# An attention kernel on eight cores: the maxima one product earlier, and half of POOL's share back on VectorE

## The chip, the cores and the metric

One Trainium2 chip, all eight NeuronCores, one image of the batch on each; the cores exchange nothing. The time of a run is the device time of the slowest core in microseconds (us). TensorE is PE, VectorE DVE, ScalarE ACT, GpSimd POOL, and SP is the queue that issues most DMAs.

## The reference

```python
t = einsum('bchw,oc->bohw', x, Wt) + bt       # x: (8, 192, 64, 64), 3 * 96 channels out
Q, V, K = t[:, :96], t[:, 96:192], t[:, 192:] # each (8, 96, 4096)
score = einsum('bcq,bck->bqk', Q, K) / sqrt(96)
index = softmax(score, axis=1)                # over the queries q, for each key k
out = einsum('bcq,bqk->bck', V, index)
y = einsum('bchw,oc->bohw', out, Wd) + bd + x
```

A core does one image: 4096 queries against 4096 keys, 96 channels wide. All is float32, and the kernel keeps close to that by splitting each operand in two float16 parts, a high and a low half.

## The kernel before, in words

The keys are taken in eight chunks of 512. A tile is 128 queries by 512 keys, one PSUM bank of scores. A chunk is a pass of 32 tiles; the first chunk is split over three short passes (numbers 0 to 2), and the passes 3 to 9 handle the other seven chunks. The change touches the passes 3 to 9, and those with maxima (3 to 8) most. There a pass goes in eight rounds of four tiles, numbered 0 to 7.

For each tile four engines work in turn:

- PE makes the scores: two long products over 128 rows (`full_scores`, L766 and L768) and one over 34 rows, the third (`third_scores`, L779). The thirds of a round's four tiles stand together, in pairs on the two halves of the array.
- ScalarE takes the exponential twice (`exponentials`): once to float16, `p_hi` (L1062), once in full float32 (L1070). The full one goes back into the score bank, or, for a tile whose low half POOL takes, into SBUF (`p_full`, listed as `x_stage`).
- The low half `p_lo`, full minus high, is made by DVE from the score bank (`lo_exponentials`, L1278) or by POOL from SBUF (`pool_lo`, L560), for the tiles in the list `POOL_LO`. POOL cannot be given a PSUM bank here, so its tiles need that copy.
- PE adds both halves times V into two accumulator banks (`add_pv`, 16 products, L814), one round later.

Beside that runs the search for the next pass's maxima. For each of its 32 products of a pass (`max_product`, L667), PE fills one of two banks `m_bank`, and DVE reduces it to a maximum per key (`take_max`, L1163); four products belong to a round. The two banks are used in turn, so a product waits for the maximum of two uses before. The turn of the attention (`turn_att`, round 3) and the two projections (`project`, rounds 4 and 5) take a use of these banks each; DVE frees those with `turned_att_lo` and `add_x`. At the end of round 6, DVE joins the maxima (`join_max`, `split_max`), and two DMAs carry them into the operands of the next pass.

A round's four score banks are `s_bank` 0 to 2 and `y_bank`. PE may write the next round's tile into a bank when the tile before has left it:

```python
def wait_s_free(eng, g):
    if g in POOL_LO:
        eng.wait_ge(p_done, g + 1)
    else:
        eng.wait_ge(p_lo_done, g + 1 - sum(h <= g for h in POOL_LO))
```

So a bank of a POOL tile is free once ScalarE has done its full exponential, that of another tile once DVE has its low half. PE waits for the banks of the first two tiles ahead of their long products, and for those of the third and fourth tile together, ahead of the first third of the round (L936 to L942). In pass 9 the fourth tile of every second round has another bank, `m_bank` 1.

Each engine takes its instructions strictly in the order of its own list, written out in the loop over rounds; semaphores hold the engines together. All orders are by hand: no scheduler moves anything.

Of the kernel before, what the change touches and what calls it, by code (L numbers as in the profile page):

```python
# [28 lines left out]
CHUNK = 512  # L29


def attention_conv_kernel(nc, x, x_parts, w_parts, wd, identity, out):
# [14 lines left out]
    HALF = CHUNK // 2  # L47
# [20 lines left out]
    FOUR = 4  # L68
# [98 lines left out]
    POOL_LO += [g for g in range(BASE[FIRST], TILES - 1) if (g - BASE[FIRST]) % FOUR == FOUR - 1]  # L167
# [5 lines left out]
    with ctx:  # L173
# [345 lines left out]
        def _(pool):  # L519
# [37 lines left out]
            def pool_lo(g):  # L557
                n = POOL_LO.index(g)
                pool.wait_ge(p_done, g + 1)
                nc.gpsimd.tensor_tensor(p_lo[:, g % P_RING, :], p_full[:, n % 2, :], p_hi[:, g % P_RING, :],  # L560
                                        ALU.subtract).then_inc(pool_lo_done, 1)
# [46 lines left out]
            for c in range(CHUNKS - 1):  # L608
                lo_tiles = [g for g in POOL_LO if BASE[c + FIRST] <= g < BASE[c + FIRST + 1]]
# [44 lines left out]
        def _(pe):  # L654
# [105 lines left out]
            def full_scores(g, dst, begin, end, start, stop):  # L760

                p = PASS_OF[g]
                c = p - FIRST + 1
                t = g - BASE[p]
                q = slice(t * P, (t + 1) * P)
                nc.tensor.matmul(dst, q_lo[:, q], k_hi[:, pass_cols(p).start + begin:pass_cols(p).start + end],  # L766
                                 start=start, stop=False)
                last = nc.tensor.matmul(dst, q_hi[:, q], k_lo[:, c * CHUNK + begin:c * CHUNK + end], start=False,  # L768
                                        stop=stop)
                if stop:  # L770
                    last.then_inc(s_made if g < TILES - 1 else end_s_made, 1)
# [153 lines left out]
            for p in range(FIRST, LAST_PASS + 1):  # L925
                for b in range(FOURS):
# [6 lines left out]
                    for g in (g0, g0 + 1):  # L933
                        wait_later_s_free(pe, g)
                        full_scores(g, s_of(g)[:, :], 0, CHUNK, True, False)
                    wait_later_s_free(pe, g0 + 2)  # L936
# [13 lines left out]
                    for n in range(FOUR):  # L950
                        for g in sums[n:n + 1]:
                            add_pv(g)
                        for of, i in due[n:n + 1][:FOUR - 1 - n]:
                            max_product(of, i)
                        if n == 0:
                            if ends:
                                for a in END_ORDER:
                                    full_scores(g0 + 3, end_s_bank[a][:, 0:HALF], a * HALF, (a + 1) * HALF, False, True)
                            full_scores(g0 + 2, s_of(g0 + 2)[:, :], 0, CHUNK, False, True)
                            if not ends:  # L960
                                full_scores(g0 + 3, s_of(g0 + 3)[:, :], 0, CHUNK, False, True)
# [4 lines left out]
                    for of, i in due[FOUR - 1:]:  # L966
                        max_product(of, i)
            for g in range(TILES - FOUR, TILES - 1):
                add_pv(g)
# [188 lines left out]
        def _(dve):  # L1158
# [176 lines left out]
            for p in range(FIRST, LAST_PASS + 1):  # L1335
                for b in range(FOURS):
# [4 lines left out]
                    lo_exponentials(g0)  # L1341
                    lo_exponentials(g0 + 1)
                    if b == (2 if p == FIRST else 1):
                        invert(p - FIRST)
                    for of, n in due[1:2]:
                        take_max(of, n)
                    lo_exponentials(g0 + 2)
                    if b == 0:
                        acc_to_sbuf(p - 1)
# [4 lines left out]
                    for of, n in due[2:3]:  # L1354
                        take_max(of, n)
                    if b in PROJECT_FOURS:
                        add_x(p - FIRST, PROJECT_FOURS.index(b))
                    for of, n in due[3:]:
                        take_max(of, n)
# [65 lines left out]
```

## Time and profile before

| | |
|---|---|
| median of 3 runs | 433.86 us (433.74 to 434.35) |
| profiled execution | 434.4 us |
| its span, slowest core (6) | 432.8 us; all cores 430.7 to 432.8 |
| PE, DVE, ACT, POOL busy in it | 408.7, 332.6, 313.7, 127.3 us |
| granted TensorE clock, mean of the cores | 0.994 to 1.000 of full speed |

A span runs from the first to the last instruction of a core. Busy times add up the listed durations; a matmul's listed duration includes its way through the array, so starts are closer together than durations say, and the same holds for DVE. All steps in this document are therefore taken from start to start.

### The profile page before, as it was taken

The page shows a single profiled execution, that of the slowest core. Times are in us where ns is not written, and L with a number is a line of the kernel's source. Part 1 is how long each engine was busy: PE and PEld are TensorE (multiplying, and loading weights), DVE is VectorE, ACT ScalarE, POOL GpSimd, SP SyncE. Part 2 cuts the span into 40 slices and gives each one's busy share as a digit, 9 for nine tenths or more (in the row PEclk, how much of TensorE's full clock was granted, in tenths as well). Part 3 has the DMA queues.
Part 4 walks back from the last instruction along what each step waited for, and adds up shares of the span by engine and source line. Part 5 has one row for each costly group of instructions (what it writes and reads, how often), then busy time and mean ns, then how long its engine had stood idle before and what let it go on. Part 6 is the DMA issues. An engine that isn't in the chain of part 4 may idle for free.

```text
span 432.8 us, 10775 instructions; the slowest of 8 cores (430.7 to 432.8 us)
## 1 busy us (share of the span) xinstructions
PE 408.7 (94%) x3368; PEld 254.3 (59%) x3368; DVE 332.6 (77%) x570; ACT 313.7 (72%) x619; POOL 127.3 (29%) x124
## 2 busy tenths in 40 slices
PE   8999899998999999999999999999999999989995
PEld 7654556664665565656655666566565565555664
DVE  5959889987877888788878887788878887844555
ACT  4866688787876777767766777577676776678883
POOL 5523745410444332122221231223211222124220
PEclk9999999999999999999999999999999999989999
DMA  7701020000000020002000200011000200020021
GB/s 189 246 17 38 3 73 30 14 0 16 2 2 1 14 76 2 2 0 87 2 2 2 69 18 2 2 32 57 1 2 2 87 2 0 2 75 2 15 61 36
DMA packets 11217, 13.87 MB, mean 32 GB/s; under 512 B 3961, under 2 KB 5977, under 8 KB 11165
## 3 DMA queue, kind: packets, MB, share of 16 engines
q1 hardware_dynamic: 10977, 13.01, 10.7%
q8 instruction: 30, 0.49, 0.5%
q10 hardware_dynamic: 188, 0.19, 0.2%
q14 instruction: 22, 0.18, 0.1%
HBM read 7.81 MB, written 3.15 MB: 25 GB/s over the span
## 4 chain that ended last, share of the span: by engine, by line
PE 72%; DVE 14%; issue 7%; ACT 3%; DMA 3%; SPq 1%; DVEq 0%; ACTq 0%
PE acc_bank L814 25%; PE m_bank L667 12%; PE s_bank L766 8%; PE s_bank L768 8%; PE s_bank L779 7%; DVE part_max L1163 7%; DVE p_lo L1278 5%; PE y_bank L768 2%; PE y_bank L766 2%; DMA x_stage<-x_parts 2%; PE s_bank L757 1%; PE s_bank L801 1%; PE s_bank L758 1%; ACT s_bank L1070 1%; DVE x_part_max L1191 1%
## 5 line engine op out<-in xcount | busy, mean ns | idle before, releaser
L1163 DVE TENSOR_REDUCE part_max<-m_bank 128x1 f32<-128x512 f32 x256 | 171.2, 684 | 59.9 <-PE m_bank L667 59.2
L1062 ACT ACTIVATE p_hi<-s_bank 128x512 f16<-128x512 f32 x200 | 119.0, 595 | 94.1 <-PE s_bank L779 82.4
L814 PE MATMUL acc_bank<-v_ops,p_hi 128*128 128x193 f16 x1024 | 158.4, 247 | 0.1
L814 PE MATMUL acc_bank<-v_ops,p_lo 128*128 128x97 f16 x1024 | 149.8, 208 | 0.0
L1278 DVE TENSOR_TENSOR p_lo<-s_bank,p_hi 128x512 f16<-128x512 f32 x192 | 127.3, 683 | 23.8 <-ACT s_bank L1070 23.7
L560 POOL TENSOR_TENSOR p_lo<-x_stage,p_hi 128x512 f16<-128x512 f32 x63 | 72.7, 1155 | 234.3 <-ACT x_stage L1070 190.3
L814 PEld LDWEIGHTS acc_bank<-v_ops,p_lo 128*128 128x128 f16 x1024 | 98.1, 98 | 29.2 <-issue 21.8
L1070 ACT ACTIVATE s_bank<-s_bank 128x512 f32<-128x512 f32 x192 | 115.1, 600 | 0.0
L814 PEld LDWEIGHTS acc_bank<-v_ops,p_hi 128*128 128x128 f16 x1024 | 100.4, 98 | 23.3 <-issue 3.9
L667 PE MATMUL m_bank<-q_hi,k_hi 96*128 96x512 f16 x256 | 97.3, 381 | 12.3 <-DVE part_max L1163 12.1
L766 PE MATMUL s_bank<-k_hi,q_lo 128*128 128x512 f16 x168 | 63.9, 381 | 1.9 <-DMA k_lo<-max_rows 1.6
L768 PE MATMUL s_bank<-k_lo,q_hi 128*128 128x512 f16 x168 | 63.7, 379 | 0.0
L667 PEld LDWEIGHTS m_bank<-q_hi,k_hi 96*128 96x128 f16 x256 | 28.8, 113 | 32.0 <-issue 26.6
L779 PE MATMUL s_bank<-v_all 34*128 34x512 f16 x168 | 33.7, 383 | 1.5 <-DVE p_lo L1278 0.8
L1062 ACT ACTIVATE p_hi<-y_bank 128x512 f16<-128x512 f32 x52 | 31.5, 606 | 0.6 <-PE acc_bank L814 0.6
L1070 ACT ACTIVATE x_stage<-y_bank 128x512 f32<-128x512 f32 x52 | 31.8, 611 | 0.0
L768 PEld LDWEIGHTS s_bank<-k_lo,q_hi 128*128 128x128 f16 x168 | 16.4, 98 | 13.2
L766 PEld LDWEIGHTS s_bank<-k_hi,q_lo 128*128 128x128 f16 x168 | 16.3, 97 | 12.1 <-issue 4.5
L779 PEld LDWEIGHTS s_bank<-v_all 34*128 34x128 f16 x168 | 6.3, 93 | 25.5 <-issue 25.5
L768 PE MATMUL y_bank<-k_lo,q_hi 128*128 128x512 f16 x52 | 19.9, 383 | 0.0
L766 PE MATMUL y_bank<-k_hi,q_lo 128*128 128x512 f16 x52 | 19.9, 383 | 0.0
L779 PE MATMUL y_bank<-v_all 34*128 34x512 f16 x52 | 19.6, 376 | 0.0
(183 smaller groups left out, 380.6 us busy)
## 6 DMA issues: line engine op xcount, KB each, us to landing
x_stage<-x_parts SPq DMA_DIRECT2D x16, 256.0 KB, 7.2
x_stage<-x SPq DMA_DIRECT2D x8, 384.0 KB, 3.7
y<-x_stage SPq DMA_DIRECT2D x14, 192.0 KB, 2.5
v_all<-q_hi SPq DMA_DIRECT2D x4, 136.0 KB
v_all<-k_hi SPq DMA_DIRECT2D x14, 34.0 KB
y<-x_stage SPq DMA_DIRECT2D x4, 96.0 KB, 1.8
q_lo<-q_hi SPq DMA_DIRECT2D x2, 128.0 KB
q_hi<-q_hi SPq DMA_DIRECT2D x2, 120.0 KB
```

The source lines that it names most:

```text
L560: nc.gpsimd.tensor_tensor(p_lo[:, g % P_RING, :], p_full[:, n % 2, :], p_hi[:, g % P_RING, :], ALU.subtract).then_inc(pool_lo_done, 1)
L667: nc.tensor.matmul(m_of("max", number)[:, :], k[:, kt, :], q_hi[0:L, cols(qb)], start=True, stop=True).then_inc(max_made, 1)
L757: nc.tensor.matmul(dst, q_hi[0:L, q], k_lo[0:L, cols(c)], start=True, stop=False)
L758: nc.tensor.matmul(dst, q_lo[0:L, q], k_hi[0:L, pass_cols(p)], start=False, stop=False)
L766: nc.tensor.matmul(dst, q_lo[:, q], k_hi[:, pass_cols(p).start + begin:pass_cols(p).start + end], start=start, stop=False)
L768: last = nc.tensor.matmul(dst, q_hi[:, q], k_lo[:, c * CHUNK + begin:c * CHUNK + end], start=False, stop=stop)
L779: last = nc.tensor.matmul(dst, q_third[rows, t * P:(t + 1) * P], k_third[rows, c * CHUNK + begin:c * CHUNK + end], start=start, stop=stop)
L814: last = nc.tensor.matmul(acc_bank[s // 2][:, a:a + width], parts[:, g % P_RING, k], v_ops[:, t, 0:width], start=(starts and s % 2 == 0 an ...
L1062: nc.scalar.activation(p_hi[:, g % P_RING, :], s, ACT.Exp, bias=P_SHIFT, scale=exp_scale)
L1070: nc.scalar.activation(full, s, ACT.Exp, bias=P_SHIFT, scale=exp_scale).then_inc(p_done, 1)
L1163: nc.vector.tensor_reduce(part_max[:, kt, qb:qb + 1], m_of("max", number)[:, :], axis=AX.X, op=ALU.max).then_inc(max_taken, 1)
L1278: nc.vector.tensor_tensor(p_lo[:, g % P_RING, :], s_of(g)[:, :], p_hi[:, g % P_RING, :], ALU.subtract).then_inc(p_lo_done, 1)
```

## The change

On PE, in a round that has four sums of the round before, the first of the four products for maxima stands behind the thirds and ahead of the first sum; the second between the long products of the third and fourth tile; the third behind the second sum; the fourth behind the third sum (and behind the turn or the projection) and ahead of the fourth sum. In round 0 of pass 3, which has two sums only, the order is written apart. On DVE, maxima and low halves alternate; the addition of `add_x` stands ahead of the last maximum, the copy of the old accumulators (`acc_to_sbuf`) at the end of round 0. POOL takes the fourth tile of rounds 0, 2, 4 and 6 only; the fourth tile of rounds 1, 3, 5 and 7 is DVE's, behind the last maximum.

```diff
     POOL_LO = list(range(BASE[1]))
-    POOL_LO += [g for g in range(BASE[FIRST], TILES - 1) if (g - BASE[FIRST]) % FOUR == FOUR - 1]
+    POOL_LO += [g for g in range(BASE[FIRST], TILES - 1) if (g - BASE[FIRST]) % (2 * FOUR) == FOUR - 1]
...
             def pool_lo(g):
+                if g not in POOL_LO:
+                    return
                 n = POOL_LO.index(g)
...
-                lo_tiles = [g for g in POOL_LO if BASE[c + FIRST] <= g < BASE[c + FIRST + 1]]
+                lo_tiles = range(BASE[c + FIRST] + FOUR - 1, min(BASE[c + FIRST + 1], TILES - 1), FOUR)
...
                     for g in (g0, g0 + 1):
                         wait_later_s_free(pe, g)
                         full_scores(g, s_of(g)[:, :], 0, CHUNK, True, False)
+                        if len(sums) < FOUR and g == g0:
+
+                            add_pv(sums[0])
+                            max_product(*due[0])
...
-                    for n in range(FOUR):
-                        for g in sums[n:n + 1]:
-                            add_pv(g)
-                        for of, i in due[n:n + 1][:FOUR - 1 - n]:
+
+                    if len(sums) == FOUR:
+                        for of, i in due[0:1]:
                             max_product(of, i)
-                        if n == 0:
-                            if ends:
-                                for a in END_ORDER:
-                                    full_scores(g0 + 3, end_s_bank[a][:, 0:HALF], a * HALF, (a + 1) * HALF, False, True)
-                            full_scores(g0 + 2, s_of(g0 + 2)[:, :], 0, CHUNK, False, True)
-                            if not ends:
-                                full_scores(g0 + 3, s_of(g0 + 3)[:, :], 0, CHUNK, False, True)
+                        add_pv(sums[0])
+                    if ends:
+                        for a in END_ORDER:
+                            full_scores(g0 + 3, end_s_bank[a][:, 0:HALF], a * HALF, (a + 1) * HALF, False, True)
+                    full_scores(g0 + 2, s_of(g0 + 2)[:, :], 0, CHUNK, False, True)
+                    for of, i in due[1:2]:
+                        max_product(of, i)
+                    if len(sums) < FOUR:
+                        add_pv(sums[1])
+                        max_product(*due[2])
+                    if not ends:
+                        full_scores(g0 + 3, s_of(g0 + 3)[:, :], 0, CHUNK, False, True)
+                    if len(sums) == FOUR:
+                        add_pv(sums[1])
+                        for of, i in due[2:3]:
+                            max_product(of, i)
+                        add_pv(sums[2])
                     if b == TURN_FOUR:
                         turn_att(p - FIRST)
                     if b in PROJECT_FOURS:
                         project(p - FIRST, PROJECT_FOURS.index(b))
-                    for of, i in due[FOUR - 1:]:
+                    for of, i in due[3:]:
                         max_product(of, i)
+                    if len(sums) == FOUR:
+                        add_pv(sums[3])
...
                     for of, n in due[0:1]:
                         take_max(of, n)
                     lo_exponentials(g0)
+                    for of, n in due[1:2]:
+                        take_max(of, n)
                     lo_exponentials(g0 + 1)
                     if b == (2 if p == FIRST else 1):
                         invert(p - FIRST)
-                    for of, n in due[1:2]:
+                    for of, n in due[2:3]:
                         take_max(of, n)
                     lo_exponentials(g0 + 2)
-                    if b == 0:
-                        acc_to_sbuf(p - 1)
+                    if b in PROJECT_FOURS:
+                        add_x(p - FIRST, PROJECT_FOURS.index(b))
+                    for of, n in due[3:]:
+                        take_max(of, n)
                     if g0 + FOUR == TILES:
                         last_lo_exponentials()
                     elif g0 + 3 not in POOL_LO:
                         lo_exponentials(g0 + 3)
-                    for of, n in due[2:3]:
-                        take_max(of, n)
-                    if b in PROJECT_FOURS:
-                        add_x(p - FIRST, PROJECT_FOURS.index(b))
-                    for of, n in due[3:]:
-                        take_max(of, n)
+                    if b == 0:
+                        acc_to_sbuf(p - 1)
```

First place: PE in a round of a middle pass, from the thirds (`v_all`) on, before the change. `m_bank` is a product for a maximum, `acc_bank` a product of a sum, `s_bank` and `y_bank` behind the thirds are the long products of the third and fourth tile.

```order
L779 MATMUL s_bank<-v_all 128x512 x3
L779 MATMUL y_bank<-v_all 128x512
L814 MATMUL acc_bank<-v_ops,p_lo 128x97
L814 MATMUL acc_bank<-v_ops,p_hi 128x193
...
L667 MATMUL m_bank<-q_hi,k_hi 128x512
L766 MATMUL s_bank<-k_hi,q_lo 128x512
L768 MATMUL s_bank<-k_lo,q_hi 128x512
L766 MATMUL y_bank<-k_hi,q_lo 128x512
L768 MATMUL y_bank<-k_lo,q_hi 128x512
```

The same stretch with the change:

```order
L781 MATMUL s_bank<-v_all 128x512 x3
L781 MATMUL y_bank<-v_all 128x512
L669 MATMUL m_bank<-q_hi,k_hi 128x512
L816 MATMUL acc_bank<-v_ops,p_lo 128x97
L816 MATMUL acc_bank<-v_ops,p_hi 128x193
...
L768 MATMUL s_bank<-k_hi,q_lo 128x512
L770 MATMUL s_bank<-k_lo,q_hi 128x512
L669 MATMUL m_bank<-q_hi,k_hi 128x512
L768 MATMUL y_bank<-k_hi,q_lo 128x512
L770 MATMUL y_bank<-k_lo,q_hi 128x512
```

The first product moved ahead of the first sum, the second in between the long products.

Second place: DVE in a plain odd round (round 1 of pass 3), whole, before the change. `part_max` is a maximum, `p_lo` a low half; the number is that of the bank.

```order
L1163 TENSOR_REDUCE part_max<-m_bank0 128x1
L1278 TENSOR_TENSOR p_lo<-s_bank2,p_hi 128x512
L1278 TENSOR_TENSOR p_lo<-s_bank0,p_hi 128x512
L1163 TENSOR_REDUCE part_max<-m_bank1 128x1
L1278 TENSOR_TENSOR p_lo<-s_bank1,p_hi 128x512
L1163 TENSOR_REDUCE part_max<-m_bank0 128x1
L1163 TENSOR_REDUCE part_max<-m_bank1 128x1
```

The same round with the change:

```order
L1180 TENSOR_REDUCE part_max<-m_bank0 128x1
L1295 TENSOR_TENSOR p_lo<-s_bank2,p_hi 128x512
L1180 TENSOR_REDUCE part_max<-m_bank1 128x1
L1295 TENSOR_TENSOR p_lo<-s_bank0,p_hi 128x512
L1180 TENSOR_REDUCE part_max<-m_bank0 128x1
L1295 TENSOR_TENSOR p_lo<-s_bank1,p_hi 128x512
L1180 TENSOR_REDUCE part_max<-m_bank1 128x1
L1295 TENSOR_TENSOR p_lo<-y_bank,p_hi 128x512
```

Seven instructions became eight, and the last is the low half of the tile in `y_bank`, which was POOL's.

Third place: DVE in round 5 of pass 3, with an addition of the projection (`x_stage`), before the change.

```order
L1163 TENSOR_REDUCE part_max<-m_bank0 128x1
L1278 TENSOR_TENSOR p_lo<-s_bank2,p_hi 128x512
L1278 TENSOR_TENSOR p_lo<-s_bank0,p_hi 128x512
L1163 TENSOR_REDUCE part_max<-m_bank1 128x1
L1278 TENSOR_TENSOR p_lo<-s_bank1,p_hi 128x512
L1163 TENSOR_REDUCE part_max<-m_bank0 128x1
L1273 TENSOR_TENSOR x_stage<-m_bank1,x_stage 96x512
L1163 TENSOR_REDUCE part_max<-m_bank0 128x1
```

With the change:

```order
L1180 TENSOR_REDUCE part_max<-m_bank0 128x1
L1295 TENSOR_TENSOR p_lo<-s_bank2,p_hi 128x512
L1180 TENSOR_REDUCE part_max<-m_bank1 128x1
L1295 TENSOR_TENSOR p_lo<-s_bank0,p_hi 128x512
L1180 TENSOR_REDUCE part_max<-m_bank0 128x1
L1295 TENSOR_TENSOR p_lo<-s_bank1,p_hi 128x512
L1290 TENSOR_TENSOR x_stage<-m_bank1,x_stage 96x512
L1180 TENSOR_REDUCE part_max<-m_bank0 128x1
L1295 TENSOR_TENSOR p_lo<-y_bank,p_hi 128x512
```

The third maximum stands ahead of the third low half now, and the addition and the fourth maximum ahead of the low half of `y_bank`.

## Rows read from the trace of the kernel before

**Rows 1.** The page, busy us (share of the span) and instructions of each engine.

```profile
PE 408.7 (94%) x3368; PEld 254.3 (59%) x3368; DVE 332.6 (77%) x570; ACT 313.7 (72%) x619; POOL 127.3 (29%) x124
```

**Rows 2.** Windows: length, busy of PE, PEld, DVE, ACT, POOL, granted clock, DMA.

```profile
101.03:149.06 48.03, 44.77 (x381) 26.63 (x379) 37.69 (x66) 36.23 (x72) 17.88 (x17) 1.00 0.02 4
149.06:336.17 187.11, 182.19 (x1577) 110.51 (x1577) 149.78 (x258) 134.65 (x265) 43.56 (x40) 1.00 0.08 21
336.17:383.40 47.23, 44.55 (x391) 27.29 (x391) 36.42 (x63) 33.67 (x67) 11.29 (x11) 1.00 0.08 23
```

**Rows 3.** Waits of PE from 101 to 378 us: total, times, longest.

```profile
PE m_bank L667 <- DVE part_max L1163: 8.0, 19, 0.9
```

**Rows 4.** Timeline, PE, round 0 of pass 8: start, us, line, operation.

```profile
336.17 0.38 PE L766 MATMUL s_bank<-k_hi,q_lo 128*128 128x512 f16 x1
...
337.12 0.60 PE L779 MATMUL s_bank<-v_all 34*128 34x512 f16 x3
...
337.66 0.22 PE L814 MATMUL acc_bank<-v_ops,p_lo 128*128 128x97 f16 x1
...
338.18 0.38 PE L667 MATMUL m_bank<-q_hi,k_hi 96*128 96x512 f16 x1
338.40 0.38 PE L766 MATMUL s_bank<-k_hi,q_lo 128*128 128x512 f16 x1
...
339.26 0.21 PE L814 MATMUL acc_bank<-v_ops,p_lo 128*128 128x97 f16 x1
```

**Rows 5.** Timeline, the same round, ACT and POOL.

```profile
338.16 0.59 ACT L1070 ACTIVATE s_bank<-s_bank 128x512 f32<-128x512 f32 x1
...
341.14 0.61 ACT L1070 ACTIVATE x_stage<-y_bank 128x512 f32<-128x512 f32 x1
...
341.90 1.16 POOL L560 TENSOR_TENSOR p_lo<-x_stage,p_hi 128x512 f16<-128x512 f32 x1 [4.42 <-ACT x_stage L1070]
```

**Rows 6.** Timeline, the same round, DVE.

```profile
338.67 0.69 DVE L1163 TENSOR_REDUCE part_max<-m_bank 128x1 f32<-128x512 f32 x1 [1.29 <-PE m_bank L667]
339.28 1.28 DVE L1278 TENSOR_TENSOR p_lo<-s_bank,p_hi 128x512 f16<-128x512 f32 x2
340.47 0.68 DVE L1163 TENSOR_REDUCE part_max<-m_bank 128x1 f32<-128x512 f32 x1
341.07 0.68 DVE L1278 TENSOR_TENSOR p_lo<-s_bank,p_hi 128x512 f16<-128x512 f32 x1
341.67 0.55 DVE L1252 COPY acc_sb<-acc_bank 128x386 f32<-128x386 f32 x1
```

**Rows 7.** Timeline, DVE and PE at the end of round 4 of pass 8.

```profile
364.33 0.68 DVE L1163 TENSOR_REDUCE part_max<-m_bank 128x1 f32<-128x512 f32 x1
364.98 0.69 DVE L1273 TENSOR_TENSOR x_stage<-m_bank,x_stage 96x512 f32<-96x512 f32 x1
365.64 0.69 DVE L1163 TENSOR_REDUCE part_max<-m_bank 128x1 f32<-128x512 f32 x1
...
365.15 0.38 PE L667 MATMUL m_bank<-q_hi,k_hi 96*128 96x512 f16 x1 [0.28 <-DVE part_max L1163]
```

**Rows 8.** Timeline: a low half behind its exponential (pass 9), thirds behind a low half (pass 3).

```profile
393.44 0.61 ACT L1070 ACTIVATE s_bank<-s_bank 128x512 f32<-128x512 f32 x1
...
394.15 0.69 DVE L1278 TENSOR_TENSOR p_lo<-s_bank,p_hi 128x512 f16<-128x512 f32 x1 [0.23 <-ACT s_bank L1070]
...
101.64 0.68 DVE L1278 TENSOR_TENSOR p_lo<-s_bank,p_hi 128x512 f16<-128x512 f32 x1
...
102.57 0.59 PE L779 MATMUL s_bank<-v_all 34*128 34x512 f16 x3 [0.52 <-DVE p_lo L1278]
```

**Rows 9.** The chain that ended last, and PE's timeline, ahead of pass 9.

```profile
378.02 0.69 DVE part_max L1163
...
383.40 0.38 PE L766 MATMUL s_bank<-k_hi,q_lo 128*128 128x512 f16 x1 [1.56 <-DMA k_lo<-max_rows]
```

**Rows 10.** Window behind that wait, columns as in rows 2.

```profile
383.40:390.00 6.60, 6.60 (x47) 4.08 (x48) 2.28 (x4) 4.46 (x9) 0.82 (x2) 0.74 0.32 99
```

## The prediction, made before the changed kernel ran

> **What bounds the kernel now.** I read the engine totals first: PE is busy 408.7 us of 432.8, DVE 332.6 (two groups of it, maxima and low halves), POOL 127.3 [rows 1]. An average does not say which wait ends last, so I cut the span next into the passes that the change touches. Passes 4 to 7 take 187.11 us, 46.78 each; pass 3 takes 48.03, pass 8 47.23 [rows 2]. In these 282 us PE waits for a maximum 19 times, 8.0 us in all [rows 3]. Then I walked one round (eight to a pass) in the timelines of PE, ScalarE and DVE, with T the start of the four short third products, the point where the round's score banks must all be free.
>
> PE, from T [rows 4]: the thirds take 0.54 (337.12 to 337.66), the sums of one tile 0.52 (to 338.18), one product for a maximum 0.22 (to 338.40), both long products of one tile 0.43 (338.40 to 339.26 for two tiles), and from the first long product of a round to its T it is 0.95 (336.17 to 337.12). A round of PE work alone is 0.54 + 4 x 0.52 + 4 x 0.22 + 2 x 0.43 + 0.95 = 5.31. Five of the eight rounds of a pass hold nothing else; the fourth (counted 3) adds the turn, those counted 4 and 5 a projection each. So 46.78 is already close to PE's own work there: what the change can win is about 2 us a pass (worked out under the first rival), most of it behind the turn and the projections, where the last product of the round waits for the third maximum. That wait can be read in a round with a projection: DVE starts the third maximum at 364.33, PE the last product 0.82 later, at 365.15, after 0.28 of idle time [rows 7].
>
> DVE [rows 6]: an instruction starts 0.60 after the one ahead of it (340.47 to 341.07; two in 338.67 to 339.28 to 340.47 by the same step), though it is listed with 0.68. A maximum starts 0.49 after its product (338.18 to 338.67). Seven instructions, 4.2 us, fit in a round; the fourth tile's score bank is freed by ScalarE's exponential, not by DVE, because POOL takes the low half from a copy in SBUF.
>
> **The change part by part.** *The order on PE* costs nothing by itself: the same products, one turn earlier. The first product of a round stands straight behind the thirds, at T+0.54. *The order on DVE* takes the wait of [rows 7] away: the third maximum starts before the third low half. *POOL's share*: every second round (1, 3, 5, 7) DVE has an eighth instruction, its last, and that one now frees the bank which PE waits for ahead of the next T. POOL loses 1.16 us of work there, but it was idle; that saves nothing. ScalarE's instructions stay, with another destination. SP's queue is as it was. The copy of the old sums moves to the end of round 0; in the walk below it starts at T+5.35 and lasts 0.55 [rows 6], while round 1 first needs it 0.76 after its own T, 5.31 + 0.76 = 6.07: hidden, by less than 0.2; if that cover is gone, the loss is the difference, once a pass.
>
> The walk of a plain odd round in the new order, from T:
> - first maximum 0.54 + 0.49 = 1.03.
> - ScalarE's second exponential of the first tile starts at 338.16, T+1.04, that of the fourth at 341.14, T+4.02 [rows 5]. A low half follows such a start by 0.71 (393.44 to 394.15) [rows 8]. So the first low half is at 1.75, not 1.63; the fourth could start at 4.73.
> - then 0.60 each: second maximum 2.35, low 2.95, third maximum 3.55, low 4.15, fourth maximum 4.75, and the low half of the fourth tile 5.35. The products are ahead of them all (by PE's steps the third product starts at 2.9, the fourth at 3.6).
> - from the start of a low half to the T that it held back: 101.64 to 102.57, 0.93 [rows 8]. Next T: 6.28.
>
> PE's own work would reach it at 5.31, so a plain odd round gets a stall of 0.97, and DVE cannot use it to get ahead, since its next maximum needs a product that stands behind that T. An even round has its last needed low half at 4.15, which lets T go at 5.08, under 5.31: PE sets it. The others: round 1 has the reciprocal too (0.1), 6.38. Round 3: the last product waits for the third maximum, 3.55 + 0.82 [rows 7] = 4.37; its maximum starts 0.49 later, the low half 0.60 after that, T 0.93 on: 6.39. Round 4 (even): the same product at 4.37, 0.22 + 0.52 + 0.95 behind it: 6.06. Round 5: an addition of 0.66 [rows 7] stands ahead of the fourth maximum: 6.94. Round 7: 6.28. The sum of a pass: 3 x 5.31 (rounds 0, 2, 6) + 6.38 + 6.39 + 6.06 + 6.94 + 6.28 = 47.98, against 46.78: +1.20.
>
> There are 23 such stalls: four in each of passes 3 to 7, three in pass 8, whose last round ends in a longer wait. Four passes: 4 x 47.98 - 187.11 = +4.8. Pass 8: rounds 0 to 5 as above, 36.39, with the 0.95 ahead of them 37.34, then from T of round 6 to the fourth maximum 4.75, and from there to the first long product of pass 9, as before, 378.02 to 383.40 = 5.38 [rows 9]: 47.47, against 47.23: +0.2. Pass 3 has the same four gates, and ScalarE works 36.2 us in it, against 33.7 in the others; what it now costs beyond 46.78, 1.25 us, either stays (+1.20) or goes under the new stalls (0). I take +0.8, nearer the first, since that work lies in even rounds mostly. Pass 9 has no maxima and another bank for the fourth tile of odd rounds, so no gate: 0.
>
> The clock: behind the wait ahead of pass 9 the granted clock was 0.74 over 6.6 us, and 1.00 in all six passes before [rows 2, 10]. PE was idle 1.56 us there [rows 9]; the new walk leaves about 1.2 (10.13 after T of round 6, less a round of 5.31, less 3.48 of PE's work in round 7 without maxima, less the 0.1 by which the listed idle is shorter than such a difference). That may spare the drop, between 0 and about 1.7 us (6.6 x 0.26). I take -0.4, nearer nothing, for the slowest core only counts and others are not far behind. The Trainium skill ("TensorE: Matmul & The Clock Gate", Part 1) says that idle time throws TensorE back to 1.2 GHz; taken on its own it would price the 23 new stalls as losses of clock too. The trace does not bear that out here: the idle times in passes 3 to 8 were up to 0.9 us long behind a maximum [rows 3], and the clock stayed at 1.00.
>
> Sum: 4.8 + 0.2 + 0.8 - 0.4 = +5.4 on a profiled execution of 434.4 (432.8 of span and 1.6 around it), 439.8. The median of the runs is 433.86, 0.54 below that execution; carried over, **439.3 us**.
>
> **The rivals.**
> *No gate (faster).* If the eighth instruction is not late, odd rounds run at PE's 5.31, rounds 3 to 5 at 6.06: 5 x 5.31 + 3 x 6.06 = 44.7, 2.1 less a pass, about 11 to 12 us in six: 422. It decides at the start of the last low half: it must be at 5.31 - 0.93 = T+4.38, not 5.35; the change breaks even when the stall is 5.4 / 23 = 0.23 shorter, near 0.74, that is, when the six steps from the first low half to the last shrink by 0.04 each. Would POOL's smaller share make DVE that much quicker? The steps that I use, 338.67 to 341.07, were taken while POOL was idle (its instruction of this round starts at 341.90, after 4.42 us of waiting [rows 5]), so nothing is there to gain. 0.09.
> *Half a gate.* The way from the thirds to the first product and from the last low half to T shorter than I read them by 0.23 together: stall near 0.74, within 0.2% of 433.86. 0.04.
> *The clock falls.* A stall of 1 us every 11.7 us could bring the granted clock down as ahead of pass 9 [rows 10]; at 1.7 us for each of even a third of the 23 stalls, 13 us: 453. Against it: 1.00 through passes 3 to 8, with a wait behind each turn. 0.05.
> *A full flush between DVE instructions.* If alternating maxima and low halves start 0.68 apart and not 0.60, the last low half comes 6 x 0.08 = 0.5 later, 11 us in 23 rounds, and even rounds lose 0.1 too: about 453. In the old order maxima and low halves stand next to each other as well, and 340.47 to 341.07 is 0.60. 0.02. The Trainium skill ("VectorE: DVE Perf Modes", The DRAIN you can't avoid) says the next operation does not start until the pipe is empty, which would give this rival's time; the trace, with starts closer than the listed durations, disagrees for these two.
>
> **How the numbers follow.** The forecast has 0.80. Faster by over 0.2% (about what a measurement tells from no change) is the first rival, 0.09; within 0.2% the second, 0.04; slower the rest, 0.87. For the forecast's own range: a step off by 0.1 in each of 23 odd rounds is 2.3 us, pass 3 0.8, the clock 1: 436.0 to 442.5, which with 0.80 holds what is asked.
>
> **What would show it.** In the new profile, PE's third products wait for DVE's low half, about 23 times, near 1 us each; DVE's list shows some 27 more low halves and POOL as many fewer; the waits for maxima in passes 3 to 8 shrink from 8.0 us to about 2 (0.3 behind each turn); even rounds run at 5.3, odd ones at 6.3 to 7. It is wrong if third products do not wait there, if odd and even rounds are alike, or if the granted clock falls below 1.00 between passes 3 and 8.

## The result: slower by 0.8%, and the profile after

The changed kernel takes 437.58 us (median of 4 runs, 436.71 to 438.00) against 433.86: ratio 1.0081, interval 1.0064 to 1.0098. The same file, run again beside the experiments, took 437.90 against 434.33, ratio 1.0085 (1.0071 to 1.0100). The forecast was 439.3, slower, with the range 436.0 to 442.5. Two runs (one of the kernel before, 484.71 us, and one of the kernel below without POOL's low halves, 478.19) had the cores of one die at a lower clock and enter no ratio.

The engines first, for the profiled execution (436.7 us, span 435.2), as in [rows 1]:

```profile
PE 403.7 (93%) x3368; PEld 253.2 (58%) x3368; DVE 349.4 (80%) x597; ACT 313.9 (72%) x619; POOL 96.3 (22%) x97
```

DVE has 27 instructions more and POOL 27 fewer, as forecast. Neither average says where the time is. The windows do, cut as in [rows 2] from the first long product of a pass to that of the next: pass 3, passes 4 to 7, pass 8, and a last one behind the start of pass 9 (length; busy of PE, PEld, DVE, ACT, POOL; granted clock; DMA share; GB/s):

```profile
101.56:149.10 47.54, 44.10 (x381) 26.72 (x379) 39.95 (x69) 35.87 (x72) 14.43 (x14) 1.00 0.02 4
149.10:339.02 189.92, 179.76 (x1580) 110.87 (x1577) 160.34 (x273) 134.88 (x265) 25.24 (x24) 1.00 0.08 21
339.02:386.76 47.74, 44.16 (x393) 27.29 (x391) 38.96 (x66) 34.00 (x67) 6.31 (x6) 1.00 0.08 23
386.76:393.00 6.24, 5.91 (x52) 3.28 (x52) 3.23 (x5) 4.47 (x9) 0.51 (x1) 1.00 0.35 105
```

Pass 3 is 0.49 shorter than before, passes 4 to 7 are 2.81 longer, pass 8 is 0.51 longer: +2.83 together. Ahead of pass 3 it is +0.53 (101.56 against 101.03), from the start of pass 9 to the end -0.96 (435.2 - 386.76 against 432.8 - 383.40); the span is 2.4 longer.

What PE waits for from 101 to 385 us (total, times, longest), beside [rows 3]:

```profile
PE s_bank L781 <- DVE p_lo L1295: 13.8, 24, 0.8
PE m_bank L669 <- DVE part_max L1180: 1.6, 7, 0.6
PE s_bank L781 <- ACT x_stage L1087: 0.4, 1, 0.4
```

The waits for a maximum went from 8.0 us to 1.6, and a wait that was hardly there took their place: thirds (L781) that wait for a low half of DVE, 24 times, 13.8 us. Of these, 23 are the gates that the forecast counted; the other, of 0.65 us, is on the third tile's bank, at the end of round 0 of pass 3. One round shows a gate: round 1 of pass 5 on DVE, with the PE rows for its thirds (203.56) and those of the two rounds behind it (209.78, 215.07), and POOL's next low half; start, us, engine, operation, and in brackets the idle time ahead and what ended it.

```profile
203.56 0.60 PE L781 MATMUL s_bank<-v_all 34*128 34x512 f16 x3
...
204.61 0.69 DVE L1180 TENSOR_REDUCE part_max<-m_bank 128x1 f32<-128x512 f32 x1 [0.48 <-PE m_bank L669]
205.29 0.69 DVE L1295 TENSOR_TENSOR p_lo<-s_bank,p_hi 128x512 f16<-128x512 f32 x1
205.90 0.68 DVE L1180 TENSOR_REDUCE part_max<-m_bank 128x1 f32<-128x512 f32 x1
...
208.36 0.68 DVE L1180 TENSOR_REDUCE part_max<-m_bank 128x1 f32<-128x512 f32 x1
208.95 0.68 DVE L1295 TENSOR_TENSOR p_lo<-y_bank,p_hi 128x512 f16<-128x512 f32 x1
...
209.78 0.59 PE L781 MATMUL s_bank<-v_all 34*128 34x512 f16 x3 [0.80 <-DVE p_lo L1295]
...
210.83 0.69 DVE L1180 TENSOR_REDUCE part_max<-m_bank 128x1 f32<-128x512 f32 x1 [1.20 <-PE m_bank L669]
...
214.53 1.16 POOL L562 TENSOR_TENSOR p_lo<-x_stage,p_hi 128x512 f16<-128x512 f32 x1 [6.23 <-ACT x_stage L1087]
...
215.07 0.60 PE L781 MATMUL s_bank<-v_all 34*128 34x512 f16 x3
```

DVE starts its last low half, on `y_bank`, 5.39 after the thirds; the next thirds start 0.83 behind it, after 0.80 of idle time on PE. Then DVE itself is idle for 1.20, since its next maximum needs a product that stands behind those thirds. The round is 6.22 long, the even round after it, whose fourth tile is POOL's, 5.29 (209.78 to 215.07). POOL stood idle for 6.23 us ahead of its one low half.

### The profile page after: what moved, and what is told of

It is laid out like the page before. It is cut to its first block, busy times and chain, and to the rows that moved or that the text cites. A ratio compares the mean times of both kernels' runs of the same rounds, so it can differ in the third digit from the quotient of the medians.

```text
span 435.2 us, 10748 instructions; the slowest of 8 cores (434.6 to 435.2 us)
## 1 busy us (share of the span) xinstructions
PE 403.7 (93%) x3368; PEld 253.2 (58%) x3368; DVE 349.4 (80%) x597; ACT 313.9 (72%) x619; POOL 96.3 (22%) x97
## 4 chain that ended last, share of the span: by engine, by line
PE 62%; DVE 16%; issue 11%; ACT 8%; DMA 1%; DVEq 0%; POOL 0%; ACTq 0%; SPq 0%; POOLq 0%
PE acc_bank L816 20%; PE m_bank L669 10%; DVE part_max L1180 8%; DVE p_lo L1295 7%; PE s_bank L781 7%; PE s_bank L768 5%; PE s_bank L770 5%; ACT s_bank L1087 4%; ACT p_hi L1079 2%; PE y_bank L768 2%; PE y_bank L770 2%; DMA x_stage<-x_parts 1%; PE s_bank L759 1%; PE s_bank L803 1%; PE s_bank L760 1%
## 5 line engine op out<-in xcount | busy, mean ns | idle before, releaser
L1180 DVE TENSOR_REDUCE part_max<-m_bank 128x1 f32<-128x512 f32 x256 | 173.3, 683 | 46.3 <-PE m_bank L669 45.1
L1295 DVE TENSOR_TENSOR p_lo<-s_bank,p_hi 128x512 f16<-128x512 f32 x192 | 131.5, 685 | 22.0 <-ACT s_bank L1087 21.9
L816 PEld LDWEIGHTS acc_bank<-v_ops,p_lo 128*128 128x128 f16 x1024 | 99.6, 98 | 12.7 <-issue 4.8
L669 PE MATMUL m_bank<-q_hi,k_hi 96*128 96x512 f16 x256 | 98.6, 386 | 6.1 <-DVE part_max L1180 5.7
L562 POOL TENSOR_TENSOR p_lo<-x_stage,p_hi 128x512 f16<-128x512 f32 x36 | 41.5, 1154 | 263.7 <-ACT x_stage L1087 185.7
L781 PE MATMUL s_bank<-v_all 34*128 34x512 f16 x168 | 33.3, 380 | 15.2 <-DVE p_lo L1295 14.6
L781 PEld LDWEIGHTS s_bank<-v_all 34*128 34x128 f16 x168 | 6.7, 93 | 40.1 <-issue 40.1
L781 PE MATMUL y_bank<-v_all 34*128 34x512 f16 x52 | 19.6, 376 | 0.0
L1087 ACT ACTIVATE x_stage<-y_bank 128x512 f32<-128x512 f32 x28 | 17.1, 610 | 0.0
```

The lines of the kernel that those rows point to most:

```text
L669: nc.tensor.matmul(m_of("max", number)[:, :], k[:, kt, :], q_hi[0:L, cols(qb)], start=True, stop=True).then_inc(max_made, 1)
L781: last = nc.tensor.matmul(dst, q_third[rows, t * P:(t + 1) * P], k_third[rows, c * CHUNK + begin:c * CHUNK + end], start=start, stop=stop)
L816: last = nc.tensor.matmul(acc_bank[s // 2][:, a:a + width], parts[:, g % P_RING, k], v_ops[:, t, 0:width], start=(starts and s % 2 == 0 an ...
L1087: nc.scalar.activation(full, s, ACT.Exp, bias=P_SHIFT, scale=exp_scale).then_inc(p_done, 1)
L1180: nc.vector.tensor_reduce(part_max[:, kt, qb:qb + 1], m_of("max", number)[:, :], axis=AX.X, op=ALU.max).then_inc(max_taken, 1)
L1295: nc.vector.tensor_tensor(p_lo[:, g % P_RING, :], s_of(g)[:, :], p_hi[:, g % P_RING, :], ALU.subtract).then_inc(p_lo_done, 1)
```

## The experiments

My theory was that DVE's eighth instruction in odd rounds holds the fourth tile's bank past the point where PE wants it, and that this alone turns a gain of the two new orders into a loss. The main rival was that it is DVE's load as such (27 more instructions of 0.68 on an engine that is 80% busy), whatever bank they hold; a second one, that the orders do not gain. Times are medians, ratios to the kernel before on the same chip. T is the start of a round's thirds, as in the prediction.

**The new orders, with POOL's old share.** One edit to the changed kernel:

```diff
-    POOL_LO += [... if (g - BASE[FIRST]) % (2 * FOUR) == FOUR - 1]
+    POOL_LO += [... if (g - BASE[FIRST]) % FOUR == FOUR - 1]
```

> The new orders on PE and DVE as they are, but POOL takes the low half of every fourth tile again. Theory (the fourth tile's bank, held until DVE's last low half, delays the thirds of the next round in every odd round; the new orders alone gain): plain rounds 5.3 us, rounds 3 to 5 6.05 each, no thirds waiting for DVE; a pass about 44.6 instead of the 47.5 measured with the whole change, so some 16 us less: 421 us. Rival A (the new orders themselves cost time, by low halves that come later): 435 or more. Rival B (odd rounds are long because DVE has too much work in all): between, near 430.

Measured: 422.22, ratio 0.9727 (0.9711 to 0.9744). Waits of PE, 101 to 372 us:

```profile
PE m_bank L669 <- DVE part_max L1180: 1.7, 6, 0.6
PE s_bank L781 <- DVE p_lo L1295: 0.7, 1, 0.7
```

The waits for maxima are as small as in the changed kernel, and those for low halves are gone but for one. From T to T it is 5.29 in most rounds and 6.05 behind the turn and the projections. So the orders are worth 11.9 us, and POOL's smaller share costs 15.4 on top of them. Once more beside later kernels:

> The new orders with POOL on every fourth tile, once more beside the next: 422.2 us.

It took 422.52, ratio 0.9725 (0.9711 to 0.9739).

**The same work on DVE, but not from the bank.** In odd rounds ScalarE writes the fourth tile's full exponential to SBUF, as it does for POOL's tiles, and DVE makes the low half from there. Ahead of that copy ScalarE waits until DVE or POOL is done with the tile that used the same place in SBUF before:

```diff
+    IN_SBUF = POOL_LO + [... if (g - BASE[FIRST]) % FOUR == FOUR - 1]
...
-            if g in POOL_LO:
+            if g in IN_SBUF:
                 eng.wait_ge(p_done, g + 1)
...
-                        act.wait_ge(pool_lo_done, n - 1)
+                        wait_p_lo(act, IN_SBUF[n - 2])
...
+                full = p_full[:, IN_SBUF.index(g) % 2, :] if g in IN_SBUF else s_of(g)[:, :]
-                nc.vector.tensor_tensor(p_lo[:, g % P_RING, :], s_of(g)[:, :], p_hi[:, g % P_RING, :],
+                nc.vector.tensor_tensor(p_lo[:, g % P_RING, :], full, p_hi[:, g % P_RING, :],
```

> The whole change, with one difference: the fourth tile of rounds 1, 3, 5, 7 keeps its full exponential in SBUF, as POOL's tiles have it, and DVE makes the low half from there. DVE has the same eight instructions in the same order; only the score bank is free once ScalarE is done. Theory (it is the bank that is held, not DVE's eighth instruction): as the run with POOL on every fourth tile, 421 us, provided that DVE's instruction from SBUF is not much longer than 0.7 us. Rival B (DVE's work is the bound in odd rounds): 437, as the whole change.

Measured: 425.23, ratio 0.9794 (0.9778 to 0.9811). DVE's last low half of a round, and the thirds, in one odd round:

```profile
250.37 0.68 DVE L1297 TENSOR_TENSOR p_lo<-x_stage,p_hi 128x512 f16<-128x512 f32 x1
...
250.39 0.60 PE L782 MATMUL s_bank<-v_all 34*128 34x512 f16 x3
```

DVE does as much as in the changed kernel, and the thirds start beside its low half, not 0.83 behind it. That takes away 12.4 of the 15.4 us: the held bank is the cost, not the load, and the main rival falls as the main cause. 3.0 us stay that I had not forecast. Half of them is round 4 of each pass, 6.29 from T to T where it was 6.05, six times: its first product, the one behind the turn, waits there for DVE's conversion of the turned tile.

```profile
PE m_bank L670 <- DVE att_lo L1284: 1.4, 6, 0.2
```

On the profiled cores, nothing else lies between the first thirds of pass 3 and the last of pass 9: 0.6 is ahead of them, where every engine's list is the same, and 0.9 behind them. The causes of these two are open.

**The low half ahead of the last maximum.** Nothing else moves:

```diff
+                    if g0 + FOUR == TILES:
+                        last_lo_exponentials()
+                    elif g0 + 3 not in POOL_LO:
+                        lo_exponentials(g0 + 3)
                     if b in PROJECT_FOURS:
                         add_x(p - FIRST, PROJECT_FOURS.index(b))
                     for of, n in due[3:]:
                         take_max(of, n)
-                    if g0 + FOUR == TILES:
-                        last_lo_exponentials()
-                    elif g0 + 3 not in POOL_LO:
-                        lo_exponentials(g0 + 3)
```

> The whole change, but the low half of the fourth tile stands ahead of the fourth maximum (and of the addition of the projection). Theory: it starts at T+4.75 instead of 5.35, the bank is free 0.6 earlier, so plain odd rounds take 5.6 instead of 6.16 and round 5 6.05 instead of 6.75; a pass 45.3 instead of 47.5, 424 us. Rival B (DVE's work is the bound): no change, 437.

Measured: 426.69, ratio 0.9831 (0.9811 to 0.9850).

```profile
240.49 0.69 DVE L1295 TENSOR_TENSOR p_lo<-y_bank,p_hi 128x512 f16<-128x512 f32 x1
...
241.33 0.59 PE L781 MATMUL s_bank<-v_all 34*128 34x512 f16 x3 [0.22 <-DVE p_lo L1295]
```

One step of DVE earlier, and a stall of 0.80 is one of 0.22: in passes 4 to 7, plain odd rounds take 5.57 to 5.63 where they took 6.16 to 6.22. This keeps POOL's small share and still beats the kernel before by 1.7%. It is 2.7 over what I expected, and on the profiled core about 1.5 of that lies in passes 3 to 8. Round 4 takes 6.18 (6.42 in pass 3) against 6.05 with POOL's old share. Its first product starts 0.82 behind DVE's conversion of the turned tile, and DVE comes to that conversion one low half later than with POOL's old share:

```profile
172.50 0.68 DVE L1283 TENSOR_TENSOR att_lo<-m_bank,att_hi 97x512 fp32r<-97x512 f32 x1
...
173.32 0.38 PE L669 MATMUL m_bank<-q_hi,k_hi 96*128 96x512 f16 x1
```

Round 5 takes 6.04, as expected, in four of the six passes, and 6.33 and 6.22 in passes 5 and 7, where it is longer in the changed kernel too.

**No low half on POOL from pass 3 on**, so that every round has the eighth instruction (the line of `POOL_LO +=` is left out):

> The whole change, and POOL takes no low half from pass 3 on: DVE has eight instructions in every round. Theory: the even rounds 0, 2 and 6 become as long as the odd ones, 6.16 instead of 5.29, and round 4 6.75 instead of 6.05: 3.3 us more in each of six passes, 457 us. If the loss is not the held bank but something that POOL's smaller share brings in all, it should grow by about the same 3.5 us that the first halving cost: 441.

The one run took 458.86, so it stands without an interval. Waits from 101 to 402 us, and windows in the columns of [rows 2]:

```profile
PE s_bank L780 <- DVE p_lo L1294: 31.7, 46, 1.7
```

```profile
100.00:115.00 15.00, 12.61 (x83) 6.82 (x81) 10.52 (x17) 9.52 (x19) 2.88 (x3) 0.81 0.03 9
115.00:130.00 15.00, 13.36 (x120) 8.64 (x118) 11.76 (x20) 10.87 (x22) 5.25 (x6) 0.96 0.00 1
130.00:400.00 270.00, 240.65 (x2095) 148.37 (x2093) 225.70 (x383) 179.75 (x353) 10.26 (x12) 1.00 0.07 19
```

The stalls double, 24 to 46, and the loss against 422.22 more than doubles: 15.4 with half of the rounds held, 36.6 with all. Some 3 us of that are the lower clock of the first 30 us, an estimate from the two windows (0.19 and 0.04 of 15 us each). From T to T, pass 4 takes 44.74 with no round held, 47.34 with half of them and 50.51 with all: 3.2 more a pass for the other half of the rounds, where 3.3 was expected. The clock fell behind one longer wait, in pass 3:

```profile
109.39 1.00 PE L780 MATMUL s_bank<-v_all 34*128 34x512 f16 x3 [1.74 <-DVE p_lo L1294]
```

Later, with a stall of 0.17 to 0.85 in every round, the granted clock stays at 1.00, the level of 2.4 GHz, for 270 us. So these stalls cost their own length and no clock.

**Each part alone**, on the kernel before: POOL's share; the order of PE's loop (its hunk of the diff); the order of DVE's loop (its hunk).

> The orders of before, only POOL's share halved. In the old order DVE's extra low half of an odd round stands behind the third low half and ahead of the third maximum. Theory: it starts at T+4.73 (behind ScalarE), so the bank delays plain odd rounds by 0.2 only, but the third maximum comes 0.6 or more later, and the last product of rounds 3 and 5 waits for it: 7.3 instead of 6.55 there; 1.8 us more a pass, 444 us. Rival (POOL's share costs nothing by itself, since DVE has idle time; only together with the new orders it does): 434 to 436.

> Only PE's new order; DVE's order and POOL's share as before. Theory: DVE still has the second maximum behind two low halves, at T+3.3, and the last product, which needs its bank, is now due at 3.6, so it waits until 4.16: plain rounds 5.85 instead of 5.4; rounds 3 to 5 wait for the third maximum at 4.5, 7.0 instead of 6.55: 3.7 us more a pass, 456 us. Rival (the earlier products are the gain, whatever DVE does): 425 to 430.

> Only DVE's new order; PE's order and POOL's share as before. Theory: the second maximum must wait for its product (T+2.66), which pushes the third low half to 4.95 and the next thirds to 5.88: plain rounds 5.9 instead of 5.4, rounds 3 to 5 6.35 instead of 6.55: 1.7 us more a pass, 444 us. Rival (alternating is the gain, whatever PE does): 425 to 430.

Measured: 445.68, ratio 1.0259 (1.0229 to 1.0288); 455.67, 1.0489 (1.0454 to 1.0524); 447.45, 1.0300 (1.0264 to 1.0335). What PE waits for, over the stretch from 101 to 395 us, the main line of each, and a second one of the last:

```profile
PE m_bank L669 <- DVE part_max L1165: 17.9, 20, 1.6
```

```profile
PE m_bank L667 <- DVE part_max L1178: 17.1, 40, 1.6
```

```profile
PE s_bank L779 <- DVE p_lo L1278: 16.3, 30, 0.7
PE acc_bank L814 <- DVE acc_sb L1252: 2.7, 6, 0.5
```

Every part loses by itself. POOL's share alone puts the eighth instruction ahead of the third maximum, on which PE's last product waits (8.0 us of such waits in [rows 3], 17.9 here). With PE's order alone the early products want their maxima early, and DVE takes them late. With DVE's order alone its maxima wait for products that PE does late, and the low halves behind them hold the banks. The first two came out within 1.7 us of the expectation. The third is 3.4 over it, and 2.7 of that is its second line, which I had not seen: in the old order of PE the first sum of round 1 stands straight behind the thirds, and waits there for the copy of the old sums, now at the end of round 0 (round 1 takes 6.44, not 5.9). Together, PE's and DVE's orders gain 12 us: the alternation needs the early products, and the early products need the alternation.

**Why the step from low half to T was 0.83, not 0.93.** PE waits ahead of the thirds for the third tile's bank and then for the fourth's. In [rows 8] it was the third tile's low half that came last, in the changed kernel it is the fourth's, behind which no second wait stands. So the two waits change places, and nothing else:

```diff
-                    wait_later_s_free(pe, g0 + 2)
                     if ends:
                         ...
                     else:
                         wait_later_s_free(pe, g0 + 3)
+                    wait_later_s_free(pe, g0 + 2)
```

> The changed kernel with one edit: ahead of the thirds, PE waits for the bank of the fourth tile first and for that of the third tile second; before it was the other way. In the traces so far thirds start 0.93 after the start of a third tile's low half that they waited for, and 0.83 after that of a fourth tile. Theory (the wait that stands last is the quicker one, and a second wait behind it costs 0.1): now the fourth tile's step is 0.93, each of 23 odd rounds 0.1 longer, 2.3 us more than the changed kernel, 439.9. Rival (the step belongs to the bank or the tile, not to the place of the wait): 0.83 as before, no change, 437.6.

> The changed kernel once more, beside the next ones on the same chip: 437.6 us, thirds that wait for the low half of the fourth tile start 0.83 behind its start.

Measured: 440.41, ratio 1.0135 (1.0119 to 1.0151), against 437.90 for the changed kernel beside it: +2.5. First the changed kernel, where in one round of pass 3 the third tile's low half is the late one:

```profile
107.39 0.68 DVE L1295 TENSOR_TENSOR p_lo<-s_bank,p_hi 128x512 f16<-128x512 f32 x1
...
108.31 0.59 PE L781 MATMUL s_bank<-v_all 34*128 34x512 f16 x3 [0.65 <-DVE p_lo L1295]
```

Then the kernel with the waits swapped: the same round, and round 1 of pass 5.

```profile
108.42 0.68 DVE L1295 TENSOR_TENSOR p_lo<-s_bank,p_hi 128x512 f16<-128x512 f32 x1
...
109.24 0.59 PE L781 MATMUL s_bank<-v_all 34*128 34x512 f16 x3 [0.55 <-DVE p_lo L1295]
...
211.09 0.68 DVE L1295 TENSOR_TENSOR p_lo<-y_bank,p_hi 128x512 f16<-128x512 f32 x1
...
212.01 0.39 PE L781 MATMUL s_bank<-v_all 34*128 34x512 f16 x2 [0.85 <-DVE p_lo L1295]
```

The two steps have changed places with the waits: 0.92 and 0.83 for third and fourth tile before the swap (107.39 to 108.31; 208.95 to 209.78), 0.82 and 0.92 after it. The tile does not matter; a wait with another one behind it costs 0.10 more. In 23 rounds that is 2.3 of the 2.5 us. In round 7 the step of the kernel with the waits swapped is 0.97 to 1.09, for which I have no cause.

**One step further.** In the kernel with the new orders and POOL's old share, PE waits for a maximum behind the turn (round 3). There the last sum goes ahead of the last product:

```diff
+                    if b == TURN_FOUR:
+                        add_pv(sums[3])
                     for of, i in due[3:]:
                         max_product(of, i)
-                    if len(sums) == FOUR:
+                    if len(sums) == FOUR and b != TURN_FOUR:
                         add_pv(sums[3])
```

> As the one ahead of it, but in round 3 the fourth sum stands ahead of the last product, in the 0.65 us that PE waits there for the third maximum. Theory: the sum (0.52) fills that wait, the product starts at 4.6 instead of 4.37, the next thirds at 5.75 instead of 6.05: 0.3 less in each of six passes, 420.4. Rival (something else is late in that round, the fourth maximum or the turn): no change, 422.2.

Measured: 421.01, ratio 0.9698 (0.9684 to 0.9711), against 422.52 without the edit on that chip: 1.5 us, and the fastest of all.

```profile
PE m_bank L669 <- DVE part_max L1182: 0.6, 1, 0.6
```

Of the six waits of before (1.7 us), the five behind a turn are gone, from 101 to 370 us; the one left was always in round 0 of pass 3. The wait behind the turn was shorter than the 0.65 of the expectation: without it the next instruction starts 4.05 after T, the product had started at 4.36, 0.31 later. By that round 3 falls, from 6.05 to 5.73. The round after it rises from 6.05 to 6.19, which gives a part back: its first product now comes 0.83 behind the conversion of the turned tile.

```profile
215.16 0.68 DVE L1285 TENSOR_TENSOR att_lo<-m_bank,att_hi 97x512 fp32r<-97x512 f32 x1
...
215.99 0.38 PE L669 MATMUL m_bank<-q_hi,k_hi 96*128 96x512 f16 x1
```

## Why the prediction was right, and what it mis-sized

**The mechanism** is the forecast's: DVE's eighth instruction of odd rounds gates the next thirds. The row with 24 waits shows where; that the bank and not the load does it is shown by DVE working from SBUF (12.4 us back), and the kernels with the low half one step earlier and with every round held give the dose.

**The walk of an odd round**, by the round shown: first maximum at T+1.05 (forecast 1.03), first low half 1.73 (1.75), steps of about 0.60, last low half 5.39 (5.35, and 0.1 for the reciprocal), then 0.83 to the next T, where 0.93 was forecast. From T to T the rounds of passes 4 to 7 take 5.29 (forecast 5.31) in rounds 0, 2 and 6, 6.22 in round 1 (6.38), 6.28 in round 3 (6.39), 6.05 in round 4 (6.06), 6.75 in round 5 (6.94), 6.16 in round 7 (6.28). Two of the four rounds 5 took longer: 7.03 in pass 5, where ScalarE's first exponential starts 0.82 after T (228.22) and not 0.54 as in pass 6, and 6.93 in pass 7; what held ScalarE is open. PE's idle time at a gate was forecast near 1 and is 0.57 in mean (13.8 less 0.65, over 23): in round 3, where the last product has waited already, it is 0.17, in round 5 it is 0.64, and in rounds 1 and 7 it is 0.62 to 0.85.

**The term that was too large** is "from the start of a low half to the T that it held back: 0.93". The row was read rightly, but it shows a wait that has a second one behind it, and the new gate is the second one. It was 0.82 or 0.83 at every gate on the fourth tile's bank: 23 x 0.10 = 2.3 us. The first low half at 1.73 and not 1.75 makes some 0.5 more, the addition at a step of 0.60 and not 0.66 (six rounds) 0.4, the 18 rounds at 5.29 and not 5.31 another 0.3; the two long rounds take 0.5 back. Together this is near 3.0, and the forecast for passes 3 to 8 was 4.8 + 0.2 + 0.8 = 5.8 against 2.83 measured.

**Pass 3 and pass 8.** By windows, pass 3 seems to refute its +0.8 (-0.49) and pass 8 its +0.2 (+0.51). But the windows are cut at the first long product, 0.95 ahead of T, so that the stall behind round 7 falls into the next pass: three stalls lie in the window of pass 3, four in that of pass 8, and the forecast had them the other way. With 0.87 moved back (round 7, 6.16 against 5.29) they read +0.4 and -0.4 (0.38 and -0.36), lower than forecast by 0.42 and 0.56, for four stalls and three. So the number guessed for pass 3 comes out, but its reason only in part. Of the 1.25 that pass 3 cost beyond the others before, 0.52 was PE's wait for a low half in [rows 8] and not ScalarE's work; with the change a sum and a product stand in that place, ahead of the first T. One wait for ScalarE is left in pass 3, the 0.4 us of the third line of waits above, in round 2.

**The clock.** PE's wait ahead of pass 9 was forecast at about 1.2 instead of 1.56 [rows 9]; it was 1.07, and the granted clock behind it 1.00 instead of 0.74 [rows 10], in the last window above. From that point to the end it is -0.96 on the two cores shown. But the drop had been on core 6 alone. The other seven cores of the kernel before waited 1.00 to 1.41 us there and kept a clock of 1.00, as core 1 did (its wait, and the window behind it in the columns of [rows 2]):

```profile
383.99 0.38 PE L766 MATMUL s_bank<-k_hi,q_lo 128*128 128x512 f16 x1 [1.40 <-DMA k_lo<-max_rows]
...
383.99:390.59 6.60, 6.28 (x57) 3.59 (x58) 2.54 (x4) 4.79 (x10) 1.79 (x2) 1.00 0.32 96
```

So the forecast of -0.4 was too careful for core 6, and too much for the others, which had nothing to win.

**From the profile to the median.** The span moved by +2.4, the medians by +3.7. The profiled execution of before was the slowest of its runs and that of after the fastest, so the medians, with their interval of 0.6 to 1.0%, decide. Core 6, whose trace the forecast was read from, also hides a part of the loss. From the first T of pass 3 to the last T of pass 9 it took 317.06 us, the other seven cores 315.2 to 315.6; with the change all eight take 318.4 to 318.8, about 3.0 more than those seven. Behind that, the end of the kernel takes 13.5 to 13.8 us, against 13.1 to 13.2 on all cores but one before: some 0.4 that the forecast does not have, of open cause. Ahead of pass 3, where every engine's list is the old one, the first T comes at 102.3 to 103.4 on the cores before and at 102.5 to 103.3 after, so the 0.53 there is spread. The total (+3.7 against +5.4) is therefore nearer to the forecast than its main term (+2.83 against +5.8), and that part is luck.

**The rivals.** *No gate*: its time, 422, is what the orders reach with POOL's old share; with the share changed, the last low half started at 5.39, and it needed 4.38. *Half a gate* asked for stalls near 0.74, each 0.23 less than forecast; they came out 0.13 less on average (5.8 less 2.83, over 23). *The clock falls*: it is 1.00 in all three windows of passes 3 to 8, and in 270 us with a stall in each round. *A full flush between DVE's instructions*: the steps are 0.61, and 0.59 for the last (205.29 to 205.90; 208.36 to 208.95), not 0.68. By its listed duration each starts 0.08 to 0.09 before the one ahead of it ends. The section of the Trainium skill that the prediction cites here ("VectorE: DVE Perf Modes", The DRAIN you can't avoid) also says that a next operation which is not held starts earlier. The prediction left that sentence out. The rows agree with it, so the section does not give this rival's time.

**A cover that was thin.** The copy of the old sums at the end of round 0 was costed at nothing, hidden by less than 0.2. That took the first sum of round 1 to be free when the copy ends, as listed, 5.90 after the T of round 0. In the changed kernel, in pass 5, it starts 0.83 behind the start of the copy:

```profile
203.58 0.55 DVE L1269 COPY acc_sb<-acc_bank 128x386 f32<-128x386 f32 x1
...
204.41 0.24 PE L816 MATMUL acc_bank<-v_ops,p_hi 128*128 128x193 f16 x1
```

That is 0.85 after T, where the first sum of round 2 starts 0.78 after its T. The gate of round 1 hides the difference. Without the gate (POOL's old share) round 1 takes 5.42 to 5.50 in passes 4 to 8 and not 5.29, so there the copy costs 0.1 to 0.2 a pass.

## What to carry to other kernels

Before work moves from an idle engine to a busy one, look at which buffer its last instruction holds and who waits for it: 27 instructions that fit into DVE's time cost 15 us because they held a PSUM bank, and 3 from a copy in SBUF. Try the parts of a change together and one by one: here two parts lose 13 and 21 us alone and gain 12 together, and the third part spends the whole gain. When a latency is read from a row, see how many waits stand between the release and the instruction that it lets go.

## What the runs showed of the hardware that was not expected

A matmul released by DVE starts 0.82 to 0.83 us after the start of DVE's 128x512 low half when that wait is the last ahead of it, and 0.92 to 0.93 when one more wait, long fulfilled, stands behind it. The same 0.82 to 0.83 lies between DVE's conversion of the turned tile and the product that waits for it (172.50 to 173.32, 215.16 to 215.99). A low half takes DVE 0.68 from SBUF as from PSUM (the listed row at 250.37 against 208.95).
